# Mamba block of an eight-core kernel: convolution taps, dt steps and chunk states given to other engines

## What was changed

The convolution's taps are read from PSUM: ScalarE writes the last tap and a shifted product for the third one, VectorE adds the first two from PSUM, GpSimd adds the shifted product, and ScalarE applies SiLU, over a ring of four accumulators and two shifted buffers; tiles 8 and 9 (B and C) come first. The steps of dt other than the cumulative sum go to ScalarE and GpSimd. The PSUM banks are given out anew, so that all eight gate projections stand before the transposes by token. The states are taken by halves: VectorE computes the lower half of the channels alone, between the decayed tiles; for the upper half ScalarE copies the seven products out of PSUM, and GpSimd multiplies and adds in SBUF. Blocks 0 to 3 wait for the lower half and for ScalarE's copies, block 4 for GpSimd's sums.

```diff
...
+        accs = (acc[:, 0, :], acc[:, 1, :], yt[:, :], mid2[:, :])
+        shifted = [xpad[:, i, 0:S] for i in range(2)]
...
+                    pe.wait_ge(dv_conv, 4 + m)
                 else:
-                    pe.wait_ge(dv_tables, 4)
...
+                    pe.wait_ge(dv_conv, n - WAVE)
...
+            z_proj(7)
+            def states(h, n):
+                at = (NCH - 1) * h + n
+                if at == 0:
+                    pe.wait_ge(dv_tables, 4)
+                elif at < 3:
+                    pe.wait_ge(act_zs, 4 + at)
+                elif at - 3 < NCH - 1:
+                    pe.wait_ge(dv_st, at - 2)
+                else:
+                    pe.wait_ge(act_st, at - 2 - (NCH - 1))
+                nc.tensor.matmul(bank[3 + at % 3][:, :].rearrange("p (m e) -> p m e", m=4), btok[:, n // 2, n % 2, :],
+                                 xdec[h][:, :, n // 2 * P:(n // 2 + 1) * P], start=True, stop=True).then_inc(pe_st, 1)
...
+                if m >= 4:
+                    if m == 4:
+                        pe.wait_ge(dv_xdec, 4)
+                    states(0, m - 4)
+            for n in range(4, NCH - 1):
+                states(0, n)
...
+                    pe.wait_ge(act_st, NCH - 1)
...
+                if m == 4:
+
+                    pe.wait_ge(pool_st, 12)
...
+            nc.scalar.activation(dt_r, bank[0][0:HEADS, :], ACT.Relu, bias=dtb[:, 0:1])
+            nc.scalar.activation(dt_e, bank[0][0:HEADS, :], ACT.Abs, bias=dtb[:, 0:1]).then_inc(act_evac, 1)
+            act.wait_ge(act_evac, 1)
+            one = k.ones[0:HEADS, 0:1]
+            link(nc.scalar.activation(dt_e, dt_e, ACT.Exp, scale=-1.0))
+            link(nc.scalar.activation(dt_u, dt_e, ACT.Identity, bias=one))
+            link(nc.scalar.activation(dt_l, dt_u, ACT.Ln))
+            link(nc.scalar.activation(dt_t, dt_l, ACT.Exp, scale=-1.0))
+            link(nc.scalar.activation(dt_w, dt_u, ACT.Identity, bias=one, scale=-1.0))
...
+            def conv_in(p):
+                i, x = CONV_TILES[p], bank[(p + 1) % WAVE]
+                act.wait_ge(pe_in, p + 2)
+                if p >= len(accs):
+                    act.wait_ge(act_silu, p - len(accs) + 1)
+                if p >= 2:
+                    act.wait_ge(pool_conv, p - 1)
+                nc.scalar.activation(accs[p % len(accs)], x[:, :], ACT.Identity, scale=convw[:, i, 3:4])
+                nc.scalar.activation(shifted[p % 2][:, 1:S], x[:, 0:S - 1], ACT.Identity, scale=convw[:, i, 2:3]).then_inc(act_evac, 1)
+            def silu(p):
+                act.wait_ge(pool_conv, p + 1)
+                nc.scalar.activation(xc[:, CONV_TILES[p], :], accs[p % len(accs)], ACT.Silu).then_inc(act_silu, 1)
 
...
+            conv_in(1)
+            act.wait_ge(pool_dt, DT)
+            act.wait_ge(dv_init, 5)
+            link(nc.scalar.activation(dA, dtd[0:64, :], ACT.Identity, scale=aneg[:, 0:1]))
+            for p in range(2, 10):
+                conv_in(p)
+                silu(p - 2)
+                if p == 3:
                     second.scalar_scaled(act, 0, 0)
-                if i == 7:
+                if p in (4, 5, 6):
+                    dt_part(p - 4)
+                if p == 6:
+                    nc.scalar.preload_act_table_set(EXP_LN)
+                    act.wait_ge(pool_dt, TO_END)
+                    link(nc.scalar.activation(dd, dd, ACT.Exp))
+                    link(nc.scalar.activation(cd8[:, :], dAc.rearrange("p (n l) -> p n l", n=NCH)[:, :, CHUNK - 1], ACT.Exp))
...
+            for n in range(NCH - 1):
+                act.wait_ge(pe_st, NCH - 1 + n + 1)
+                nc.scalar.copy(prev[:, n, 512:1024], bank[3 + (NCH - 1 + n) % 3][:, :]).then_inc(act_st, 1)
...
+            def dt_first():
+                pool.wait_ge(act_dt, LESS)
+                link(nc.gpsimd.tensor_tensor(dt_w, dt_e, dt_w, ALU.add))
+                link(nc.gpsimd.tensor_tensor(dt_t, dt_w, dt_t, ALU.mult))
+                link(nc.gpsimd.tensor_tensor(dt_l, dt_l, dt_t, ALU.add))
+                link(nc.gpsimd.tensor_tensor(dtd[0:64, :], dt_r, dt_l, ALU.add))
...
+            def add_tap(p):
+                pool.wait_ge(dv_conv, p + 1)
+                at = accs[p % len(accs)]
+                nc.gpsimd.tensor_tensor(at, at, shifted[p % 2], ALU.add).then_inc(pool_conv, 1)
+            second.gpsimd_bound(pool, 0)
+            second.gpsimd_ve(pool, 0)
+            dt_first()
+            add_tap(0)
+            add_tap(1)
+            second.gpsimd_bound(pool, 1)
+            add_tap(2)
+            dt_to_end()
+            add_tap(3)
+            second.gpsimd_ve(pool, 1)
+            add_tap(4)
+            dt_rest(0)
+            add_tap(5)
+            dt_rest(1)
+            add_tap(6)
+            second.gpsimd_bound(pool, 2)
+            add_tap(7)
+            pool.wait_ge(early, EARLY)
+            dt_last()
+            add_tap(8)
+            add_tap(9)
...
+            def add_state(n):
+                upper = [prev[:, i, 512:1024].rearrange("p (h e) -> p h e", e=HP) for i in (n - 1, n)]
+                pool.wait_ge(act_st, n)
+                if n > 1:
+                    pool.wait_ge(pool_st, 2 * (n - 1))
+                nc.gpsimd.tensor_tensor(left, upper[0], cd[:, n, HEADS // 2:HEADS].unsqueeze(2).broadcast_to([P, HEADS // 2, HP]),
+                                        ALU.mult).then_inc(pool_st, 1)
+                pool.wait_ge(act_st, n + 1)
+                pool.wait_ge(pool_st, 2 * n - 1)
+                nc.gpsimd.tensor_tensor(upper[1], upper[1], left, ALU.add).then_inc(pool_st, 1)
...
+            def conv(p):
+                i, x, at = CONV_TILES[p], bank[(p + 1) % WAVE], accs[p % len(accs)]
+                v.wait_ge(act_evac, p + 2)
+                taps(nc.vector.scalar_tensor_tensor(out=at[:, 3:S], in0=x[:, 0:S - 3], scalar=convw[:, i, 0:1],
+                                                    in1=at[:, 3:S], op0=ALU.mult, op1=ALU.add))
+                nc.vector.scalar_tensor_tensor(out=at[:, 2:S], in0=x[:, 0:S - 2], scalar=convw[:, i, 1:2],
+                                               in1=at[:, 2:S], op0=ALU.mult, op1=ALU.add).then_inc(dv_conv, 1)
...
+                v.wait_ge(act_dt, DA)
+                nc.vector.tensor_tensor_scan(dAc, reset[:, :], dA, 0.0, ALU.mult, ALU.add).then_inc(dv_order, 1)
+            second.vector_fwd(v, 0, 0)
+            conv(0)
+            second.vector_fwd(v, 0, 1)
+            conv(1)
+            cumulated()
+            conv(2)
+            conv(3)
+            second.vector_back(v, 0, 0)
+            conv(4)
+            second.vector_fwd(v, 1, 0)
+            conv(5)
+            second.vector_fwd(v, 1, 1)
+            conv(6)
+            second.vector_den(v, 0)
+            conv(7)
...
+            def state(n):
+                dst = prev[:, n, 0:512]
+                if n:
+                    v.wait_ge(dv_st, n)
+                    nc.vector.tensor_tensor(dst.rearrange("p (h e) -> p h e", e=HP), prev[:, n - 1, 0:512].rearrange("p (h e) -> p h e", e=HP),
+                                            cd[:, n, 0:HEADS // 2].unsqueeze(2).broadcast_to([P, HEADS // 2, HP]), ALU.mult).then_inc(dv_steps, 1)
+                    v.wait_ge(dv_steps, 10 + n)
+                v.wait_ge(pe_st, n + 1)
+                if n == 0:
+                    nc.vector.tensor_copy(dst, bank[3][:, :]).then_inc(dv_st, 1)
+                else:
+                    nc.vector.tensor_tensor(dst, dst, bank[3 + n % 3][:, :], ALU.add).then_inc(dv_st, 1)
...
+            for m in range(5):
+                decayed(m)
             for n in range(NCH - 1):
+                state(n)
+                if n < 3:
+                    decayed(n + 5)
+                else:
+                    if n == 3:
+
+                        v.wait_ge(pe_z, HT)
+                    second.vector_finish(v, n - 3)
+
...
+                        if tile_at(n, 2) == 1:
+
+                            v.wait_ge(pool_st, 12)
                         third.vector_fwd(v, tile_at(n, 2), 1)
...
```

More of the change, by code:

```diff
@@ L373, in mamba_phase @@
         prev = work[:, 0:14, :].rearrange("p (n h) e -> p n (h e)", h=2)
-        dt_v, dt_e, dt_u, dt_l, dt_t, dA, dAc, dd = (work[0:HEADS, i, :] for i in range(8))
-        r1, r2 = work[0:HEADS, 8, :], work[0:HEADS, 9, :]
+        dt_r, dt_e, dt_u, dt_l, dt_t, dA, dAc, dd = (work[0:HEADS, i, :] for i in range(8))
+        r1, r2, dt_w = (work[0:HEADS, i, :] for i in (8, 9, 11))
         dtd = work[:, 18, :]
@@ L421, in mamba_phase @@
             sem("act_" + n) for n in "evac silu dt exp ex sq rinv zs w".split())
-        dv_conv, dv_steps, dv_tables, dv_xdec, dv_cd, dv_st, dv_xeo, dv_m, dv_y, dv_res, dv_order, dv_init = (
-            sem("dv_" + n) for n in "conv steps tables xdec cd st xeo m y res order init".split())
-        dv_parts = sem("dv_parts")
+        dv_conv, dv_steps, dv_tables, dv_xdec, dv_st, dv_xeo, dv_m, dv_y, dv_res, dv_order, dv_init = (
```

(204 more changed lines are left out.)

74 lines of the change are left out of this document (12 added, 62 removed).

## The computation

```python
def _causal_conv1d_silu(xBC, w):
    b, s, c = xBC.shape
    k = w.shape[1]
    xp = jnp.pad(xBC, ((0, 0), (k - 1, 0), (0, 0)))
    out = xp[:, 0:s, :] * w[:, 0]
    for i in range(1, k):
        out = out + xp[:, i:i + s, :] * w[:, i]
    return jax.nn.silu(out)

def _ssd_chunk_scan(x, dt, A, B, C, D, chunk):
    ...
    dA = dtr * A
    dAc = jnp.cumsum(dA, axis=2)
    ...
    xdt = xr * dtr[..., None]
    y_diag = jnp.einsum('bclhn,bcshn,bclsh,bcshp->bclhp', Ch, Bh, Lmat, xdt)
    dA_last = dAc[:, :, -1:, :]
    decay_states = jnp.exp(dA_last - dAc)
    states = jnp.einsum('bclhn,bclh,bclhp->bchpn', Bh, decay_states, xdt)
    chunk_decay = jnp.exp(dA_last[:, :, 0, :])

    def step(carry, inp):
        dec, st = inp
        new = carry * dec[:, :, None, None] + st
        return (new, carry)
    ...
    y_off = jnp.einsum('bclhn,bclh,bchpn->bclhp', Ch, jnp.exp(dAc), prev)
    y = (y_diag + y_off).reshape(b, s, h, p)
    return y + x * D[None, None, :, None]
```

## Where the time went without the edit

| what | value |
|---|---|
| time before, median of 3 runs | 533.43 us (532.35 to 533.5) |
| the profiled execution's own time | 533.17 us |
| its span on the slowest core | 531.4 us |
| spans of the eight cores | 511.5 to 531.4 us |
| VectorE (DVE) busy in the span | 367.7 us, 69% |
| TensorE (PE) busy in the span | 416.4 us, 78% |
| ScalarE (ACT) busy in the span | 277.1 us, 52% |
| GpSimd (POOL) busy in the span | 184.5 us, 35% |

### Profiler output for the unedited kernel

One profiled execution on the slowest core, in us unless ns is written; L12 is line 12 of the kernel. 1 busy time (PEld: TensorE's weight loads), 2 busy tenths in 40 slices (PEclk: granted clock), 3 DMA queues, 4 the chain that ended last, 5 costly groups with the idle time before them and its releaser, 6 DMA issues. The chain is left out here.

```text
span 531.4 us, 7345 instructions; the slowest of 8 cores (511.5 to 531.4 us)
## 1 busy us (share of the span) xinstructions
PE 416.4 (78%) x2630; PEld 232.2 (44%) x2630; DVE 367.7 (69%) x602; ACT 277.1 (52%) x470; POOL 184.5 (35%) x182
## 2 busy tenths in 40 slices
PE   0199996189797776799237697999994899999985
PEld 0033442144364553343212343445781455666664
DVE  4796699966779997472734754188867966578725
ACT  3856963427175796954358973153712344535421
POOL 2763003534716698200000000056626733334300
PEclk9999998579877878688557888788897699999999
DMA  8980002002294225900092000835665000000001
GB/s 222 327 257 7 1 11 34 0 0 61 53 316 134 58 62 198 282 37 0 17 339 120 0 1 1 218 121 139 203 192 159 1 2 0 1 2 2 0 1 39
DMA packets 15415, 48.05 MB, mean 90 GB/s; under 512 B 4564, under 2 KB 6996, under 8 KB 13204
## 3 DMA queue, kind: packets, MB, share of 16 engines
q1 hardware_dynamic: 14516, 41.30, 26.7%
q10 hardware_dynamic: 864, 6.29, 3.7%
HBM read 40.57 MB, written 3.87 MB: 84 GB/s over the span
## 5 line engine op out<-in xcount | busy, mean ns | idle before, releaser
L559 PE MATMUL m_bank<-cin,big 128*128 128x512 f32 (+1 forms) x112 | 52.0, 614 | 18.1 <-DVE cin L215 18.1
L2045 ACT ACTIVATE work<-a_bank,a_nmax 128x128 f32<-128x128 f32 (+3 forms) x64 | 33.2, 524 | 54.6 <-DVE a_nmax L2154 54.5
L2090 POOL TENSOR_SCALAR work<-work,a_total 128x128 f32<-128x128 f32 (+3 forms) x64 | 35.8, 573 | 53.8 <-DVE a_total L2160 53.8
L2154 DVE TENSOR_REDUCE a_nmax<-a_bank 128x1 f32<-128x128 f32 (+3 forms) x64 | 28.3, 485 | 23.8 <-PE a_bank L1896 23.7
L559 PEld LDWEIGHTS m_bank<-cin,big 128*128 128x128 f32 (+1 forms) x112 | 20.6, 191 | 47.6 <-issue 44.8
L1894 PE MATMUL a_bank<-a_keys,a_q 64*128 64x128 f32 (+3 forms) x128 | 29.2, 535 | 7.7 <-ACT work L2045 5.8
L906 ACT ACTIVATE m_late<-m_bank 128x512 f32<-128x512 f32 x32 | 19.0, 597 | 28.2 <-PE m_bank L662 28.0
L1940 PE MATMUL a_bank<-a_q,big 128*128 128x256 f32 x128 | 33.2, 386 | 0.0
L1867 PE MATMUL a_bank<-big,wq 128*128 128x256 f32 x128 | 31.6, 414 | 0.8 <-ACT a_values L2015 0.8
L1867 PEld LDWEIGHTS a_bank<-big,wq 128*128 128x128 f32 x128 | 26.7, 209 | 6.1 <-ACT a_values L2015 1.3
L1450 PE MATMUL f_bank<-big,f_xq 128*128 128x512 bf16 x64 | 20.4, 483 | 9.1 <-ACT f_h L1532 6.5
(11 more groups left out here) (326 smaller groups left out, 1027.6 us busy)
## 6 DMA issues: line engine op xcount, KB each, us to landing
big<-in_w1T SPq DMA_DIRECT2D x2, 2048.0 KB, 14.1
work<-in_w2T SPq DMA_DIRECT2D x2, 2048.0 KB, 13.6
wq<-in_wq SPq DMA_DIRECT2D x1, 4096.0 KB, 21.7
big<-in_wo ACTq DMA_DIRECT2D x1, 4096.0 KB, 17.8
big<-in_winT SPq DMA_DIRECT2D x1, 2048.0 KB, 20.4
m_wout<-in_woutT SPq DMA_DIRECT2D x1, 2048.0 KB, 12.9
big<-in_winT SPq DMA_DIRECT2D x1, 2016.0 KB, 17.8
work<-in_fT SPq DMA_DIRECT2D x6, 256.0 KB, 5.3
```

The lines of the kernel that those rows point to most:

```text
L559: mm = nc.tensor.matmul(out[0:width, :], win[:, i, first:first + width], cin[:, i, :], start=(i == 0), stop=(i == CT - 1))
L2045: nc.scalar.activation(probs[:, n % NP_, 0:w], scores_bank(n)[:, 0:w], ACT.Exp, bias=nmax[:, n % NT:n % NT + 1], accum_out=total[:, n % NT ...
L2090: nc.gpsimd.tensor_scalar(probs[:, n % NP_, 0:w], probs[:, n % NP_, 0:w], total[:, n % NT:n % NT + 1], 1.0, ALU.mult, ALU.mult).then_inc(p ...
L2154: nc.vector.tensor_reduce(nmax[:, n % NT:n % NT + 1], scores_bank(n)[:, 0:w], AX.X, ALU.max, negate=True).then_inc(dv_max, 1)
```

## Expected

It took 49 to 113 us as mostly VectorE's work, then 29.6 us as alternation with waits for TensorE and GpSimd-paced states. Gains 6 + 5.5 less 4 given back make 7.5 us, so 526 us, range 518 to 534.

## Timing with the edit

New time over old: 0.9749, so faster.

The changed kernel takes 520.88 us where the kernel before took 533.46 in the same comparison (medians). One of its four runs, 538.61 us, fell in a slower state of one die and stands outside the ratio, which is 0.9749 (0.9716 to 0.9782), or 13.4 us of 533.46. The profiled execution took 519.36 us, its slowest core 517.4 us.

The account below looks back on a forecast made before the run.

Parts of the forecast that it names:

- Some 6 us of VectorE's 17 us in the convolution stage arrive: From 49 to 113 us: 17 us of work leaves VectorE (tap 7.9, dt about 9.4); about 6 us expected to arrive.
- the third convolution tap, counted at 7.9 us: Convolution: one of three taps a tile taken off VectorE, 10 x 0.79 = 7.9 us of its work.
- 5.5 us from the lower half of the states scanned by VectorE alone, with the projections done earlier: Last table copy to last state, 29.6 us before: about 24 us with handoffs expected, saving 5.5 us.
- 3 us given back to ScalarE's copies: Start of the blocks: their first transpose now waits for ScalarE's seven copies, costing 3 us.
- 1 us to GpSimd's backlog: In the blocks: their first bound stands behind GpSimd's 14 us of upper states, costing 1 us.
- Everything later should shift whole: After the blocks' first waits: all later work should start earlier by the whole net gain, 7.5 us.
- The rival, a ring of three engines at 4 us a tile: Convolution: 4 us a tile instead of 2.7 eats 13 us; GpSimd's backlog holds the blocks; 537 us; slower 0.16.

## Looking back

### Why the prediction was right in direction and too small

The forecast was 526 us in a range of 518 to 534, faster by 7.5 us; the kernel took 520.88 us (median) and was faster by 13.4 us (ratio 0.9749). The main cause, shown by undoing parts: the dt steps moved off VectorE, and the last two gate projections moved on TensorE ahead of the transposes by token. With the dt steps put back alone the kernel lost 4.7 us (ratio 0.9838), with the two projections put back alone 6.0 us (0.9862), and with both 11.7 us (0.9968). Each of these is good to some 2.5 us, and they set the changed kernel's ratio against ratios from other chips; on one chip, putting the dt steps back on top of the projections took the kernel from 517.91 to 523.41 us. The 1.7 us left for all other parts together are within that error.

- **"Some 6 us of VectorE's 17 us in the convolution stage arrive."** (The 17 us are the busy time taken off it.) The size was near: the first decayed tile (the first tile by token multiplied by its decays, where the stage ends) came 4.9 us earlier. The last table before it was done 9.0 us earlier, but 4 us went again into waiting for TensorE, whose gate projections now stand first. The parts were not equal, though. The dt steps carry it (4.7 us); the third convolution tap, counted at 7.9 us, carries nothing: with it back on VectorE the kernel took 511.97 us (ratio 0.9701), if anything 2.6 us less. In the new convolution VectorE waits about 7 us, which took in the tap's products, and GpSimd's sum is one more step between the last product and SiLU. The dt steps put back took 11.4 us on VectorE, more than those waits. As each was put back with the other still moved, it is not shown what dt would be worth with the tap left on VectorE.
- **"5.5 us from the lower half of the states scanned by VectorE alone, with the projections done earlier."** This is the step that failed, in size and in cause. Two causes were put into one term, and the arithmetic was done on the halves. With the old order of the states put back, the kernel kept its ratio (0.9744). The projections alone were worth 6.0 us: in their old place they made VectorE wait 3.7 and 3.0 us between decayed tiles, which is already more than the 5.5. From the first decayed tile to the last state that VectorE writes the kernel took 17.1 us instead of 29.1, 12 us less.
- **The clock in that price.** With the two projections put back, the granted clock of TensorE was 0.66 to 0.83 from 100 to 110 us on six of eight cores, and the blocks (which follow the states) began 81.3 to 82.8 us after the convolution's first product; on the two cores at 1.00 they began after 78.0 us, in the changed kernel at 0.97 to 1.00 after 75.7 to 76.1. So at that point about 2 us of the price are the place itself at the full clock, and the rest came with the lower clock, as far as one profile shows. The forecast had no term for it.
- **"3 us given back to ScalarE's copies, 1 us to GpSimd's backlog."** The first was too small: from VectorE's last state at 124.0 us to the blocks' first tile at 130.6 there are 6.6 us (6.1 on the cores at the full clock), which ate the lead of the halves. The second did not appear: from the first to the end of the last masked product the blocks took 63.1 us (64.6 before).
- **"Everything later should shift whole."** It did: 10.1 us at the start of the blocks, 12.7 at the end; on cores 4 to 7, at the full clock early in the blocks, 11.5 and 12.7. Where the rest comes from was not tried.
- **The rival, a ring of three engines at 4 us a tile.** The convolution took 3.1 us a tile (53.3 to 84.5 us for ten), while the old loop had taken 4.6 (49.8 to 95.4).

That the sum came as near as it did owes something to luck: the saving of 5.5 us and the 3 us given back were both too small, and they pull in opposite directions. From the first decayed tile to the blocks the forecast saved 2.5 us net, the kernel 5.3 (23.7 instead of 29.0).

### What to carry to other kernels

Price each part of a change by what the next engine waits for where the part ends, not by the busy time that it takes away: 7.5 us of convolution products taken off VectorE were worth nothing, and two projections that no engine did faster were worth 6.0 us, because in their old place VectorE stood still behind them, on most cores at a lower clock of TensorE. Where two causes stand in one term of a sum, price each alone. A recurrence that ends earlier gains nothing if what follows it waits for another engine's share of the same data.

### What the runs showed of the hardware

VectorE's work with two inputs in SBUF took longer beside GpSimd's. In the changed kernel a product of states, 0.68 us otherwise, took 1.54 us while GpSimd multiplied; the convolution's products, with one input in PSUM, stayed at 0.72 to 0.75 us beside GpSimd's sums. VectorE's timeline, then GpSimd's:

```profile
123.52 0.68 DVE L1245 TENSOR_TENSOR work<-work 128x512 f32<-128x512 f32 x1
...
125.51 1.54 DVE L1245 TENSOR_TENSOR work<-work 128x512 f32<-128x512 f32 x1
...
125.16 1.34 POOL L1080 TENSOR_TENSOR x<-work 128x512 f32<-128x512 f32 x1 [20.89 <-ACT work L923]
```

Of the fourteen dt instructions put back on VectorE, a product and a sum with two inputs in SBUF that ran beside GpSimd's sums for the tap took 1.64 us each where others took 0.68. A copy there took 1.38 us that had taken 0.42 in the kernel before, where GpSimd stood idle: it has only one input in SBUF, so two inputs are not the whole condition.

The Trainium skill says in "GPSIMD Engine Reference", section 1 (Specifications), that GpSimd shares its SBUF interfaces with VectorE and that instructions with two SBUF inputs contend; these rows agree (1.54 us against 0.68).

TensorE's granted clock was 1.00 from 70 to 80 us and 0.50 from 85 to 90 us, behind 6.57 us in which it stood idle (0.67 over 80 to 90): full and half level (2.4 and 1.2 GHz) in one stretch. The gate projection after that wait took 6.54 us for eight matmuls, the next 4.21. On core 5, whose clock was 0.50 from 85 to 90 us and 1.00 from 95 us on, they took 5.67 and 3.70. With the two projections put back between the transposes, core 0 showed the same behind an idle 3.82 us: 5.46 us for the first projection at a granted clock of 0.66, 3.60 for the second at 1.00.
